# The heads' matmuls in halves of 64 rows, two side by side on different banks

**Profile.** One profiled execution on the slowest core, in us unless ns is written; L12 is line 12 of the kernel. 1 busy time (PEld: TensorE's weight loads), 2 busy tenths in 40 slices (PEclk: granted clock), 3 DMA queues, 4 the chain that ended last, 5 costly groups with the idle time before them and its releaser, 6 DMA issues.

```text
span 2445.9 us, 37002 instructions; the slowest of 8 cores (2443.0 to 2445.9 us)
## 1 busy us (share of the span) xinstructions
PE 2365.1 (97%) x13090; PEld 1077.7 (44%) x13090; DVE 1379.2 (56%) x1628; ACT 1058.8 (43%) x1171; POOL 346.8 (14%) x472
## 2 busy tenths in 40 slices
PE   5799998999999999999999999999999999999996
PEld 2344443444444444444444443444444544444443
DVE  7668663787778777787778775001233343333225
ACT  2452113666666666666666674000322222212003
POOL 2100001122212221222212220000111101111110
PEclk9999999999999999999999999999999999999998
DMA  9954521659697787969695023634555656668765
GB/s 147 170 93 84 99 50 20 91 77 119 85 114 110 90 111 86 119 81 119 89 110 85 1 70 85 192 139 158 204 190 190 199 180 198 202 201 276 233 210 194
DMA packets 54434, 322.31 MB, mean 132 GB/s; under 512 B 14320, under 2 KB 18416, under 8 KB 37360
## 3 DMA queue, kind: packets, MB, share of 16 engines
q0 software_dynamic: 42128, 176.28, 45.9%
q1 hardware_dynamic: 12128, 143.67, 16.7%
HBM read 429.07 MB, written 92.27 MB: 213 GB/s over the span
## 4 chain that ended last, share of the span: by engine, by line
PE 92%; DVE 4%; issue 1%; ACT 1%; DMA 1%; DVEq 0%; POOL 0%; ACTq 0%; POOLq 0%
PE MB L1253 35%; PE Qb L819 11%; PE PC L841 9%; PE SL L758 9%; PE UP L322 7%; PE SL L767 6%; PE KVb L798 4%; PE KVb L805 4%; PE KA L264 4%; DVE wtmp L445 1%; DMA wkva_b<-wkva 1%; PE LG L1290 1%; PE SB L1278 1%; DVE ot L1502 1%; PE SL L850 1%
## 5 line engine op out<-in xcount | busy, mean ns | idle before, releaser
L910 ACT ACTIVATE PT<-SL,negB 128x1024 bf16<-128x1024 f32 x512 | 570.0, 1114 | 343.0 <-PE SL L767 197.5
L1009 DVE TENSOR_TENSOR acc<-acc,PT 128x1024 f32<-128x1024 f32 x416 | 527.2, 1267 | 57.7 <-ACT PT L910 30.2
L1253 PE MATMUL MB<-wp,ln2T 128*128 128x512 bf16 x2048 | 453.8, 379 | 0.0
L1253 PE MATMUL MB<-wp,out_all 128*128 128x512 bf16 x2048 | 445.6, 379 | 0.0
L819 PE MATMUL Qb<-q_cT,wqb 128*128 128x512 bf16 x1152 | 326.5, 382 | 2.4 <-DVE q_nT L962 1.3
L841 PE MATMUL PC<-PT,v 128*128 128x512 bf16 x1024 | 304.9, 379 | 4.2 <-DVE oc L1016 1.7
L758 PE MATMUL SL<-q_nT,k_nT 128*128 128x512 bf16 x1024 | 304.5, 379 | 2.7 <-DVE negB L993 1.6
L1253 PEld LDWEIGHTS MB<-wp,out_all 128*128 128x128 bf16 x2048 | 199.5, 98 | 236.9 <-issue 0.4
L1253 PEld LDWEIGHTS MB<-wp,ln2T 128*128 128x128 bf16 x2048 | 199.4, 98 | 236.0
L1518 DVE BATCH_NORM_STATS2 stt<-ofh 128x6 f32<-128x512 bf16 x128 | 88.8, 694 | 340.9 <-ACT ofh L1402 333.6
L1515 DVE TENSOR_TENSOR ofh<-MB,ex 128x512 bf16<-128x512 f32 x64 | 44.2, 690 | 235.1 <-PE MB L1264 235.1
(11 more groups left out here) (170 smaller groups left out, 1957.7 us busy)
## 6 DMA issues: line engine op xcount, KB each, us to landing
wp<-wo_s SPq DMA_DIRECT2D x32, 2048.0 KB, 8.8
wp<-wb_s SPq DMA_DIRECT2D x32, 2048.0 KB, 10.4
wo_s<-wo POOLq DMA_DIRECT2D x16, 2048.0 KB, 23.3
wb_s<-wbt POOLq DMA_DIRECT2D x16, 2048.0 KB, 23.3
wqb<-wqb POOLq DMA_DIRECT2D x16, 1152.0 KB, 18.0
xp<-xb POOLq DMA_DIRECT2D x64, 256.0 KB, 10.1
x_own<-xt POOLq DMA_DIRECT2D x24, 512.0 KB, 25.4
wqa<-wqa POOLq DMA_DIRECT2D x12, 1024.0 KB, 8.8
```

Of the source, the lines that this page charges most:

```text
L910: s.activation(out=PT[e % NPT], in_=SL[slot_of(r)][:], func=AF.Exp, bias=negB[h % 2], scale=CSCALE).then_inc(s_exp, 1)
L1009: v.tensor_tensor(out=acc_b if r == KT - 1 else acc_f, in0=acc_f, in1=PT[e % NPT], op=ALU.add).then_inc(s_add, 1)
L1253: inst = t.matmul(MB[tt][:], act, WP[wplace(pc)][:, k2, :], start=(k == 0), stop=(k == 31 and st < 2))
```

**Starting point.**

| | before |
|---|---|
| time, median of 2 runs | 2492.34 us (2448.39 and 2536.28) |
| profiled execution, its time | 2447.4 us |
| profiled execution, its span | 2445.9 us |
| PE, PEld busy | 2365.1, 1077.7 us |
| DVE, ACT, POOL busy | 1379.2, 1058.8, 346.8 us |
| PE instructions | 13090 |
| granted TensorE clock, mean | 0.991 |

**Task.**

```python
q = (q_c @ w_qb).reshape(b, s, NH, QK).transpose(0, 2, 1, 3)      # QK = 64 rope + 128 nope
kst = (k_c @ w_kvb).reshape(b, s, NH, ND + VD).transpose(0, 2, 1, 3)
scores = jnp.einsum('bhqd,bhkd->bhqk', query, key_s) * scaling     # key_s: nope and rope parts
attn = jax.nn.softmax(scores, axis=-1)
out = jnp.einsum('bhqk,bhkd->bhqd', attn, v)
```

**Patch.** Each matmul of 128 rows of the heads becomes two of 64 rows, on row groups 0 to 63 and 64 to 127. Two halves that stand together write different banks; the second half of each bank follows later, behind a semaphore that the first half raised. The work goes in rounds (8 a head): two score tiles, two value tiles of the round before, one key or value unit, and four (in the last round eight) query matmuls. The last two heads, which have no queries left to build, keep their units in matmuls of 128 rows. The feed-forward and the compression stages are not touched. The orders of ScalarE and VectorE follow the rounds.

```diff
-    USES = [f"S{r}" for r in range(0, 6)] + ["SUM"] + \
-        [f"S{r}" for r in range(6, 12)] + ["GUARD"] + \
-        [f"S{r}" for r in range(12, 16)]
-
-    QROUNDS = [6, 1, 1, 4, 2, 1, 2, 1, 1, 5, 4, 1, 3, 2, 2, 0]
+    USES = [f"S{r}" for r in range(0, 4)] + ["SUM"] + \
+        [f"S{r}" for r in range(4, 14)] + ["GUARD"] + \
+        [f"S{r}" for r in range(14, 16)]
+
+    NR = KT // 2
+    QPIECE = [0, 4, 8, 12, 16, 20, 24, 32]
+    QEXTRA = 28
+    QOUT = (2, 5, 7)
+    RPARTS = (0, 1, 2, 4)
+    RSUM, RGUARD = 1, 6
...
-    def t_nope(t, h, r, first):
-        for c in range(2):
+    def t_nope(t, h, r, i):
+        for g in range(2):
+            c = i ^ g
             inst = t.matmul(SL[slot_of(r)][:, c * 512:(c + 1) * 512],
-                            k_nT[h % 2][:, r * 128:(r + 1) * 128],
-                            q_nT[h // 2 % 2][h % 2][:, c * 512:(c + 1) * 512],
-                            start=first, stop=not first)
+                            k_nT[h % 2][64 * g:64 * g + 64, r * 128:(r + 1) * 128],
+                            q_nT[h // 2 % 2][h % 2][64 * g:64 * g + 64,
+                                                    c * 512:(c + 1) * 512],
+                            start=(i == 0), stop=(i == 1))
...
+    def t_scores_a(t, h, r):
+        t_scores_ready(t, h, r)
+        t_nope(t, h, r, 0)
+        t_rope(t, h, r).then_inc(s_shf, 1)
+
+    def t_scores_b(t, h, r):
+        t.wait_ge(s_shf, 16 * h + r + 1)
+        t_nope(t, h, r, 1).then_inc(s_sc, 1)
...
+    def t_value_half(t, h, r, g, c, start, stop):
+        return t.matmul(PC[:, c * 512:(c + 1) * 512],
+                        v_sb[h % 2][64 * g:64 * g + 64, r * 128:(r + 1) * 128],
+                        PT[(16 * h + r) % NPT][64 * g:64 * g + 64,
+                                               c * 512:(c + 1) * 512],
+                        start=start, stop=stop)
...
+    def t_values_a(t, h, r):
+        t_values_ready(t, h, r)
+        for kt in (r, r + 1):
+            for g in range(2):
+                inst = t_value_half(t, h, kt, g, g, kt == 0, False)
+        inst.then_inc(s_vhf, 1)
+
+    def t_values_b(t, h, r):
+        if r % 2 == 0:
+            t.wait_ge(s_vhf, 8 * h + r // 2 + 1)
+        for g in range(2):
+            inst = t_value_half(t, h, r, g, 1 - g, False, r == KT - 1)
         inst.then_inc(s_pv, 1)
...
+    def t_kv_quarter(t, h, n, g, i):
+
+        p, j = divmod(h, 2)
+        rows = slice(64 * g, 64 * g + 64)
+        if n < 4:
+            inst = t.matmul(KVb[:], wkvb_b[p % 2][rows, i, j * 256:j * 256 + ND],
+                            k_cT[rows, i, n * 512:(n + 1) * 512],
+                            start=(g == 0 and i == 0), stop=(g == 1 and i == 3))
+        else:
+            kt = (n - 4) * 4 + i
+            for k in range(KVK):
+                inst = t.matmul(KVb[:, i * 128:(i + 1) * 128],
+                                k_cT[rows, k, kt * 128:(kt + 1) * 128],
+                                wkvb_b[p % 2][rows, k, j * 256 + ND:j * 256 + 256],
+                                start=(g == 0 and i == 0 and k == 0),
+                                stop=(g == 1 and i == 3 and k == KVK - 1),
+                                skip_group_check=True)
+        return inst
+
+    def t_query_half(t, p, m, g, first):
+        u, k = divmod(m, QRK)
+        c = u % 2
+        rows = slice(64 * g, 64 * g + 64)
+        return t.matmul(Qb[:], wqb_b[p % 2][rows, k, QCOL[u]:QCOL[u] + 128],
+                        q_cT[rows, k, c * 512:(c + 1) * 512],
+                        start=(k == 0 and first), stop=(k == QRK - 1 and not first))
+
+    def t_units_a(t, h, n, p, m, i0, i1):
+        if i0 == 0:
+            t.wait_ge(s_kve, 8 * h + n)
+            if m % QRK == 0:
+                t.wait_ge(s_que, 6 * p + m // QRK)
+        for i in range(i0, i1):
+            t_query_half(t, p, m + i, 1, True)
+            inst = t_kv_quarter(t, h, n, 0, i)
+        if i1 == 4:
+            inst.then_inc(s_uhf, 1)
+
+    def t_units_b(t, h, n, p, m, i0, i1):
+        if i0 == 0:
+            t.wait_ge(s_uhf, 8 * (h - 1) + n + 1)
+        for i in range(i0, i1):
+            inst = t_query_half(t, p, m + i, 0, False)
+            if i == 3 and (m + 4) % QRK == 0:
+                inst.then_inc(s_qu, 1)
+            inst = t_kv_quarter(t, h, n, 1, i)
+        if i1 == 4:
+            inst.then_inc(s_kvu, 1)
...
+    def t_round(t, h, n, p):
+
+        r, m = 2 * n, 36 * (h % 2) + QPIECE[n]
+        hv, u = (h, r - 2) if n >= 1 else (h - 1, KT - 2)
+        if n == NR - 1:
+            t_extra(t, h, p, hv, u)
+        elif n == RSUM + 1:
+            t_scores_a(t, h, r)
+            t_values_a(t, hv, u)
+            t_scores_b(t, h, r)
+            t_scores_a(t, h, r + 1)
+        else:
+            t_scores_a(t, h, r)
+            t_scores_a(t, h, r + 1)
+            t_scores_b(t, h, r)
+            if hv >= 0:
+                t_values_a(t, hv, u)
+            t_scores_b(t, h, r + 1)
+        t_units_a(t, h + 1, n, p, m, 0, 2)
+        if n in (RSUM + 1, NR - 1):
+            t_scores_b(t, h, r + 1)
+        t_units_a(t, h + 1, n, p, m, 2, 4)
+        if hv >= 0:
+            t_values_b(t, hv, u)
+        if n == RSUM and h >= 1:
+            t_sums_a(t, h - 1)
+        if n == RGUARD:
+            t_guard_a(t, h + 1)
+        if hv >= 0:
+            t_values_b(t, hv, u + 1)
+        t_units_b(t, h + 1, n, p, m, 0, 1)
...
+        t_units_b(t, h + 1, n, p, m, 1, 4)
```

More of the change, by code:

```diff
@@ L684, in build_program @@
     s_sum = sem("sums_done")
+    s_shf = sem("scores_first_halves")
+    s_vhf = sem("values_first_halves")
+    s_uhf = sem("units_first_halves")
+    s_mhf = sem("sums_first_halves")
+    s_ghf = sem("guard_first_halves")
+    s_xhf = sem("extra_first_halves")
     s_ln = sem("sums_log")
@@ L722, in build_program @@
     Qb = psB.enter_context(nc.psum_tensor("Qb", [128, 512], F32))
-    USES = [f"S{r}" for r in range(0, 6)] + ["SUM"] + \
-        [f"S{r}" for r in range(6, 12)] + ["GUARD"] + \
-        [f"S{r}" for r in range(12, 16)]
-    QROUNDS = [6, 1, 1, 4, 2, 1, 2, 1, 1, 5, 4, 1, 3, 2, 2, 0]
-    QSTART = [sum(QROUNDS[:r]) for r in range(KT + 1)]
+    USES = [f"S{r}" for r in range(0, 4)] + ["SUM"] + \
[7 more added lines that the diff above has]
+    RSUM, RGUARD = 1, 6
     QCOL = [2 * ND, 2 * ND, 0, 0, ND, ND]
@@ L754, in t_slot_free, with t_rope @@
             t.wait_ge(s_exp, 16 * hp + int(USES[p][1:]) + 1)
-    def t_nope(t, h, r, first):
-        for c in range(2):
+    def t_nope(t, h, r, i):
+        for g in range(2):
+            c = i ^ g
             inst = t.matmul(SL[slot_of(r)][:, c * 512:(c + 1) * 512],
-                            k_nT[h % 2][:, r * 128:(r + 1) * 128],
-                            q_nT[h // 2 % 2][h % 2][:, c * 512:(c + 1) * 512],
-                            start=first, stop=not first)
+                            k_nT[h % 2][64 * g:64 * g + 64, r * 128:(r + 1) * 128],
+                            q_nT[h // 2 % 2][h % 2][64 * g:64 * g + 64,
+                                                    c * 512:(c + 1) * 512],
+                            start=(i == 0), stop=(i == 1))
         return inst
-    def t_rope(t, h, r, first):
+    def t_rope(t, h, r):
         j = h % 2
@@ L769, in t_rope, with t_scores_ready @@
                             q_rT[h // 2 % 2][64 * c:64 * c + 64, j * 512:(j + 1) * 512],
-                            start=first, stop=not first)
+                            start=False, stop=False)
         return inst
-    def t_scores(t, h, r):
+    def t_scores_ready(t, h, r):
         p, j = divmod(h, 2)
@@ L780, in t_scores @@
                 t.wait_ge(s_neg, 1)
-        if r % 2 == 1:
-            t_nope(t, h, r, False).then_inc(s_sc, 1)
-            return
         t_slot_free(t, h, f"S{r}")
[L785 to L788, removed]
+    def t_scores_a(t, h, r):
[5 more added lines that the diff above has]
+        t_nope(t, h, r, 1).then_inc(s_sc, 1)
     def t_kv_half(t, h, r):
@@ L826, in t_guard @@
         t.wait_ge(s_sqk, h + 1)
-        if h >= 1:
-            t_slot_free(t, h - 1, "GUARD")
         g = SL[slot("GUARD")]
@@ L832, in t_guard, with t_guard_keys, t_guard_queries, t_guard_a @@
                  start=True, stop=True).then_inc(s_gmm, 1)
-    def t_values(t, h, r):
-        t.wait_ge(s_exp, 16 * h + r + 1)
+    def t_guard_keys(t, g, first):
+        return t.matmul(SL[slot("GUARD")][:, 0:S // 8], ones128[64 * g:64 * g + 64, :],
+                        sq_k[64 * g:64 * g + 64, :], start=first, stop=not first)
+    def t_guard_queries(t, g, first):
+        return t.matmul(SL[slot("GUARD")][:, 512:512 + Q // 8],
+                        ones128[64 * g:64 * g + 64, :],
+                        sq_q[64 * g:64 * g + 64, :], start=first, stop=not first)
+    def t_guard_a(t, h):
+        t.wait_ge(s_sqk, h + 1)
+        t_slot_free(t, h - 1, "GUARD")
+        t_guard_keys(t, 0, True)
+        t_guard_queries(t, 1, True).then_inc(s_ghf, 1)
```

(146 more changed lines are left out.)

**Predicted.** TensorE was taken as the bound, busy 798.92 of 800 us, so only a shorter matmul stream helps. From 2447 us, 48 for switches came off and 8 for waits was added: about 2407 us, range 2384 to 2452.

**Effect.** The edit cost 1.6% of the run time.

| | before | after |
|---|---|---|
| median time | 2447.63 us, 10 runs | 2487.91 us, 11 runs |
| ratio to before | | 1.016 (95%: 1.0148 to 1.0172) |
| profiled execution, its span | 2445.9 us | 2485.6 us |
| PE, PEld busy | 2365.1, 1077.7 us | 2342.9, 1255.0 us |
| DVE, ACT, POOL busy | 1379.2, 1058.8, 346.8 us | 1371.9, 1056.9, 302.4 us |

The kernel is 1.6% slower, 40 us. In some executions the cores of one die run long at a lower clock: the ratios leave these out, the medians do not, and where every execution of a kernel has them, the cores of the other die are compared.

A forecast was written before the change was run, and what follows sets the result against it.

The forecast's parts named there:

- eight changes of matmul shape a head: Around the rope matmuls in 30 heads: entry 0.09 and exit 0.11 us vanish, 0.2 us per switch, 48 us gained.
- waits between first and second halves: TensorE waits between the halves of a bank; mostly covered by 0.43 us of other work, 5 to 10 us lost.
- The sum: Whole kernel: 2447 us, less 48 for switches, plus 8 for uncovered waits, about 2407 us; columns to be streamed stay the same.
- A second term: Heads 30 and 31: the prediction said only that they keep their switches, and put no added time on them.
- The rival named: Value units: if 0.056 us per 128-column matmul is the issue rate, 40 halves take 2.24 us, costing 61 us; kernel 2468 us.

**Why the prediction was wrong.**

Measured is 2487.91 us, 1.6% slower, where 2407 us was forecast, with a range of 2384 to 2452 us.

**The net gain was nearly right, in part by luck.** The forecast: eight changes of matmul shape a head cost 0.2 us each, 48 us in thirty heads, and waits between first and second halves take back 5 to 10 us. During the heads GpSimd has the output and feed-forward weights converted from DRAM to DRAM, 2 MB at a time. With these conversions moved behind the heads, so that nothing stops PE, thirty heads take 990.3 us instead of 1034.2: 43.9 us net against 38 to 43 forecast. But the waits took back nothing (PE is idle for 0.1 us in those thirty heads), so the switches, if all of the gain is theirs, gave 43.9 us and not 48: one term was about 4 us too high, the other 5 to 10, and they nearly cancel.

**The main cause, which the sum lacked: TensorE ran out of instructions.** The sum counted columns and waits, and took the instruction stream as free. Halving adds 5652 matmuls and as many weight loads to TensorE (13090 to 18742 of each). Its instructions arrive by DMA in blocks of 256, and a block that lasted 14.5 us or more now lasts down to 7.2 us. The packet with the next block starts late while weights are converted: a median of 5.4 us after the current block's first instruction, up to about 10, and 1.8 us with the conversions moved behind the heads. The trace of the slowest core has 17 stops of over 1 us with no releaser, 46.6 us, each at the same place modulo 256 instructions, and 44.4 us at half clock (it fell to 0.50 granted during or just after ten of these stops). Of these 44.4 us, 5.6 lie in idle time and the rest costs about 19 us more. With all shorter idle pieces (3.3 us) that is about 69 us, against the gain of 43.9: 25 us, where thirty heads are 28.3 us longer (1062.5 and 1034.2). The last 3 us are not accounted for (2.7 to 4.9 on the six cores with complete records). Two different edits each took the stops away or nearly: moving the conversions behind the heads (no stop on any core, all halves in place) and making the value units, the densest part of the stream, of whole matmuls again, so that a block lasts 11.5 us or more (0 to 3.7 us a core, with the conversions in place and the packets no earlier). The cause is the two together: a denser instruction stream, and large transfers that delay it.

**A second term was missing.** The forecast left the last two heads as they were, except for their switches. They are 11.9 us longer on every core, since without query matmuls the round of two score tiles waits for ScalarE's exponentials (PE waits 18.2 us there, 5.8 before); with these two heads in the old order they took 10.6 us less.

**The rival named was the wrong one.** It held that 128-column matmuls with their loads might not be issued faster than 0.056 us each, which would cost 61 us. In the value units four of them and a query half go in 0.22 us (query halves start at 506.26, 506.48, 506.91 and 507.12 us on the slowest core), 0.043 us each. The number of instructions did decide, but through their delivery and not their issue. A hint was in the page of before: 111 packets on the instruction queue, beside a queue whose packets filled 45.9% of all 16 engines' time.

**The unevenness was not considered.** Between the best and the worst core the stops in thirty heads differ by 22 us (24.5 and 46.6). A cost that falls unevenly on eight cores counts at its worst.

What stays open: which transfers just ahead of a block's packet hold it up, and by which queue they meet, isn't shown; only that conversions do it, and most of it where two follow each other at once (183 of the 286 us of stops on eight cores fall into the head behind such a pair). A padding of whole matmuls as dense as the halved value units wasn't tried. The one tried, no-operations behind the whole matmuls, was thinner (9.5 us for the shortest block), cost 2 us a head by itself, and had 6 stops of 1.1 to 1.7 us on eight cores.

**What to carry to other kernels.**

A change that multiplies instructions at constant work has a price beyond issue: work out how long 256 instructions of an engine last in the densest stretch, and hold that against the delay of the instruction queue's packets while the large transfers run. Here blocks of 7.2 us met packets that started up to 10 us late, and TensorE stopped; with blocks of 11.5 us or more and the same delay it hardly did. An idle engine with "issue" and no releaser, in the middle of a sequence without waits, at one place modulo 256, is the sign of it. Spread large background transfers before making a stream denser: with one conversion a head instead of two in every fourth, the same kernel was about 27 us faster.

**What the runs showed of the hardware.**

- Halves of 64 rows on different banks ran side by side without loss through all changes of operands: pairs at 0.21 to 0.22 us, PE busy 800.00 of 800 us with the conversions moved behind the heads. Between 128-row and 64-row matmuls a change cost about 0.1 us in each direction (0.09 and 0.11 us in the kernel before).
- A block of TensorE's instructions is 256, one packet of 16.4 KB (28,352 recorded instructions and 111 packets, 40,724 and 159). After a stop PE went on about 1.3 us after the packet had ended. No packet in the table of the experiments started more than 1.3 us ahead of the block before the one it carries, so a late one was felt within one block.
- No-operations in TensorE's stream aren't free behind full matmuls: 350 a head made the median head about 2 us longer (34.6 us, then 36.5 to 36.9 us), with 0 to 2.9 us of stops in all thirty heads.
- During or just after many of the longer stops the granted clock fell to 0.50 (1.2 GHz) for 3.4 or 6.8 us, most of it while the engine was at work again: 510.4 to 517.2 us at 0.50, with PE idle from 508.3 to 512.1.
